# Attention scores of a cross-attention layer: heads in 32-row tiles of TensorE, or operands stacked through DRAM for one product per head

### Which function is being tuned?

```python
Q = _split_heads(query @ Wq.T + bq, B, LQ)       # 16 x 16 heads x 512 x 32
K = _split_heads(key @ Wk.T + bk, B, LK)
V = _split_heads(value @ Wv.T + bv, B, LK)
scores = jnp.einsum('bhqd,bhkd->bhqk', Q, K) / np.sqrt(HD)
scores = jnp.where(mask[:, None, :, :] == 0, jnp.float32(-1000000000.0), scores)
attn = jax.nn.softmax(scores, axis=-1)
ctx = jnp.einsum('bhqk,bhkd->bhqd', attn, V)
out = ctx.transpose(0, 2, 1, 3).reshape(B, LQ, H) @ Wo.T + bo
x = out + query
mu = jnp.mean(x, axis=-1, keepdims=True)
var = jnp.mean(jnp.square(x - mu), axis=-1, keepdims=True)
return (x - mu) / jnp.sqrt(var + EPS) * ln_g + ln_b
```

### What was edited?

The high and low parts of a tile of Q or K are written to one buffer each, stored to DRAM, and loaded back so that each head has its own 96 partitions by 512 columns: high, low, high for Q and high, high, low for K. One product over 96 rows then gives a head's scores for the maxima. For the shifted scores two more rows are added, the two parts of the maxima on the Q side and -1 on the K side, so that one product over 98 rows gives the scores less the maxima. The `minus`/`max_rows` product is gone. The exponential of two heads can start when their two products are done (`scored` counts twice in a unit). K and Q tiles move to earlier places in the order of tiles, there is one more unit before the first, and slots of weights (3 to 2), raw input (8 to 7) and context (6 to 5) are fewer. The first half of an output tile is no longer cut into 32-column products.

```diff
-START = -14
+START = -15
-KS, QS, PS, CS, RAW, WS = 4, 3, 4, 6, 8, 3
+SS, PS, CS, RAW, WS = 3, 3, 5, 7, 2
+KEPT = 4
+STACKED = 3 * FULL
+ROWS_IN = 2 * FULL
...
-    SLOT = {0: ("V", 0, 3), 1: ("K", 0, 3), 2: ("O", -1, 0), 3: ("Q", 0, 3),
-            4: ("O", -1, 1), 5: ("O", -1, 2), 6: ("O", -1, 3), 7: ("K", 1, 0),
-            8: ("Q", 1, 0), 9: ("V", 1, 0), 10: ("K", 1, 1), 11: ("Q", 1, 1),
-            12: ("K", 1, 2), 13: ("V", 1, 1), 14: ("V", 1, 2), 15: ("Q", 1, 2)}
+    SLOT = {0: ("K", 0, 3), 1: ("Q", 0, 3), 2: ("O", -1, 0), 3: ("O", -1, 1),
+            4: ("O", -1, 2), 5: ("K", 1, 0), 6: ("Q", 1, 0), 7: ("O", -1, 3),
+            8: ("K", 1, 1), 9: ("Q", 1, 1), 10: ("V", 1, 0), 11: ("K", 1, 2),
+            12: ("Q", 1, 2), 13: ("V", 1, 1), 14: ("V", 1, 2), 15: ("V", 1, 3)}
...
+    def stack_group(self, y):
+        g, k = divmod(y + 8, NC)
+        return g if k == 0 and 0 <= g < GROUPS else None
...
+            def keep_halves(tile):
+                g, i = tile[1] * NG + tile[2], PLAN.qk[tile]
+                done = (q_stacked if tile[0] == "Q" else k_stacked)
+                if g >= KEPT:
+                    sp.wait_ge(done[(g - KEPT) % SS], STACKED * ((g - KEPT) // SS + 1))
+                kept = stack_scratch[0 if tile[0] == "Q" else 1, g % KEPT]
+                sp.wait_ge(hi_out, i + 1)
+                sp.dma_start(kept[0], qk_hi[:, :].bitcast(FP32)).then_inc(halves_kept, FULL)
+                sp.wait_ge(lo_out, i + 1)
+                sp.dma_start(kept[1], qk_lo[:, :].bitcast(FP32)).then_inc(halves_kept, FULL)
+
+            def stack(kind, g):
+                if g >= SS:
+                    sp.wait_ge(scored, 2 * NC * (g - SS + 1))
+                elif g == 2:
+                    sp.wait_ge(wk_scratch, 2 * FULL)
+                sp.wait_ge(halves_kept, 2 * FULL * (PLAN.qk[kind, g // NG, g % NG] + 1))
+                dst, done = (q_stack, q_stacked) if kind == "Q" else (k_stack, k_stacked)
+                kept = stack_scratch[0 if kind == "Q" else 1, g % KEPT]
+                for part, src in enumerate((0, 1, 0) if kind == "Q" else (0, 0, 1)):
+                    sp.dma_start(
+                        dst[part * D:(part + 1) * D, g % SS * HG:(g % SS + 1) * HG, :].bitcast(FP32),
+                        kept[src].rearrange("(h d) n -> d h n", d=D)).then_inc(done[g % SS], FULL)
...
             for y in range(START, END):
+                if PLAN.stack_group(y) is not None:
+                    stack("K", PLAN.stack_group(y))
+                    stack("Q", PLAN.stack_group(y))
...
+                tile = PLAN.tile(y - 1)
+                if tile and tile[0] in "QK":
+                    keep_halves(tile)
...
             def exp(u, wave):
-                act.wait_ge(scored, u + 1)
+                act.wait_ge(scored, 2 * u + wave + 1)
...
-            def scores(y, wave):
...
-                for part, (a, b) in enumerate(((0, 0), (1, 0), (0, 1))):
-                    for h in (2 * wave, 2 * wave + 1):
-                        if item:
-                            rows_h = slice(h * D, (h + 1) * D)
-                            mm = nc.tensor.matmul(
-                                ring[:, (n + h % 2) % 2],
-                                q[rows_h, g % QS, a, c * P:(c + 1) * P],
-                                k[rows_h, g % KS, b, :], start=part == 0, stop=part == 2)
...
-            def subtract_maxima(y):
...
+            def score(y, h):
...
+                if n >= 2:
+                    pe.wait_ge(ring_free, n - 1)
+                if c == 0 and h == 0:
+                    pe.wait_ge(q_stacked[g % SS], STACKED * (g // SS + 1))
+                    pe.wait_ge(k_stacked[g % SS], STACKED * (g // SS + 1))
+                at = g % SS * HG + h
+                nc.tensor.matmul(ring[:, n % 2], q_stack[0:3 * D, at, c * P:(c + 1) * P],
+                                 k_stack[0:3 * D, at, :], start=True,
+                                 stop=True).then_inc(ring_filled, 1)
+
+            def shifted_scores(u, wave):
+                if not 0 <= u < UNITS:
+                    return
+                g, kc = divmod(u, NC)
+                if kc == 0 and wave == 0:
+                    pe.wait_ge(max_loaded[g % SS], ROWS_IN * (g // SS + 1))
+                    if g == 0:
+                        pe.wait_ge(minus_ones, 1)
+                pe.wait_ge(seeded, 2 * u + wave + 1)
+                for h in (2 - 2 * wave, 3 - 2 * wave):
+                    at = g % SS * HG + h
+                    mm = nc.tensor.matmul(exp_banks[:, h],
+                                          k_stack[0:3 * D + 2, at, kc * P:(kc + 1) * P],
+                                          q_stack[0:3 * D + 2, at, :], start=False, stop=True,
+                                          skip_group_check=True)
                 mm.then_inc(scored, 1)
...
-                    if kind == "O" and half == 0:
-                        for d in range(0, P, D):
-                            nc.tensor.matmul(proj_bank[d:d + D, 0], a[:, d:d + D], b, start=m == 0,
-                                             stop=False)
-                        continue
...
             for y in range(START, END):
                 prologue(y)
-                scores(y, 0)
+                shifted_scores(y, 0)
+                score(y, 0)
+                score(y, 1)
                 if PLAN.tile(y - 1):
                     projection(PLAN.tile(y - 1), 1)
-                scores(y, 1)
-                if 0 <= y < UNITS:
-                    subtract_maxima(y)
+                shifted_scores(y, 1)
+                score(y, 2)
+                score(y, 3)
```

More of the change, by code:

```diff
@@ L121, in xattn_program @@
     w_scratch = nc.dram_tensor("w_scratch", (2 * NG, P, 2, NK, P), FP32, kind="Internal").ap()
+    stack_scratch = nc.dram_tensor("stack_scratch", (2, KEPT, 2, P, L), FP32, kind="Internal").ap()
     max_scratch = nc.dram_tensor("max_scratch", (2, HG, 2, HG, NC, D), FP32, kind="Internal").ap()
@@ L135, in xattn_program @@
         raw = sb("raw", [P, RAW, L])
-        q = sb("q", [P, QS, 2, L], FP32R)
-        k = sb("k", [P, KS, 2, L], FP32R)
-        max_rows = sb("max_rows", [P, 2, L], FP32R)
+        q_stack = sb("q_stack", [P, SS * HG, L], FP32R)
+        k_stack = sb("k_stack", [P, SS * HG, L], FP32R)
+        qk_hi, qk_lo = sb("qk_hi", [P, L], FP32R), sb("qk_lo", [P, L], FP32R)
         maxes = sb("maxes", [P, 2, HG, NC])
@@ L199, in xattn_program @@
         max_stored = sem("max_stored")
-        max_loaded = [sem(f"max_loaded{n}") for n in range(2)]
+        max_loaded = [sem(f"max_loaded{n}") for n in range(SS)]
+        halves_kept, minus_ones = sem("halves_kept"), sem("minus_ones")
+        q_stacked = [sem(f"q_stacked{n}") for n in range(SS)]
+        k_stacked = [sem(f"k_stacked{n}") for n in range(SS)]
         tail_done, tail_biased = sem("tail_done"), sem("tail_biased")
@@ L276, in _ @@
             load_weight(WqT, probs[:, 1], wq_loaded)
-            for t in range(NK):
+            for t in range(NK - 1):
                 load_raw(0, 1, t)
@@ L284, in _ @@
                 sp.dma_start(dst[:, :], src).then_inc(consts_loaded, FULL)
+            load_raw(0, 1, NK - 1)
+            def keep_halves(tile):
[20 more added lines that the diff above has]
+                        kept[src].rearrange("(h d) n -> d h n", d=D)).then_inc(done[g % SS], FULL)
             def move_maxes(g):
@@ L288, in move_maxes @@
                 if g >= 2:
-                    sp.wait_ge(max_loaded[g % 2], 2 * FULL * (g // 2))
-                    sp.wait_ge(scored, NC * (g - 1))
+                    sp.wait_ge(max_loaded[(g - 2) % SS], ROWS_IN * ((g - 2) // SS + 1))
+                if g >= SS:
+                    sp.wait_ge(scored, 2 * NC * (g - SS + 1))
                 sp.dma_start(max_scratch[g % 2].rearrange("b a h c i -> (b a h c) i"),
@@ L294, in move_maxes @@
                 for part in range(2):
+                    row = q_stack[3 * D + part:3 * D + part + 1, g % SS * HG:(g % SS + 1) * HG, :]
                     sp.dma_start(
[L296 to L299, removed]
+                        row.bitcast(FP32).rearrange("p h (c b i) -> p (h c) b i", c=NC, b=HG),
+                        max_scratch[g % 2, :, part:part + 1].rearrange("b a h c i -> a (h c) b i")
+                    ).then_inc(max_loaded[g % SS], FULL)
             for y in range(START, END):
+                if PLAN.stack_group(y) is not None:
+                    stack("K", PLAN.stack_group(y))
+                    stack("Q", PLAN.stack_group(y))
                 if PLAN.max_group(y) is not None:
                     move_maxes(PLAN.max_group(y))
-                if y == -8:
+                if y == -10:
+                    scratch(0, (ctxT[:, 0:NG], k_stack[:, 2 * HG:3 * HG].bitcast(FP32)), wk_split,
+                            wk_scratch)
+                tile = PLAN.tile(y - 1)
+                if tile and tile[0] in "QK":
+                    keep_halves(tile)
+                if y == -9:
```

(113 more changed lines are left out.)

10 lines of the change are left out of this document (3 added, 7 removed).

### Where does the old version spend its time?

How to read it: one execution, slowest core, us unless ns; L and a number is a source line. 1 busy time by engine, 2 the same in 40 slices (tenths; PEclk the granted TensorE clock), 3 DMA queues, 4 the chain that set the end, 5 groups by cost and what they waited for, 6 DMA issues and landing times.

```text
span 1825.4 us, 35936 instructions
## 1 busy us (share of the span) xinstructions
PE 1744.5 (96%) x13556; PEld 870.1 (48%) x13556; DVE 1147.2 (63%) x2836; ACT 1346.8 (74%) x1537; POOL 1287.9 (71%) x836
## 2 busy tenths in 40 slices
PE   5879999999999999999999999999999999999987
PEld 3535455454544545454454545545454454545432
DVE  5646666666666676666667566666666666666643
ACT  2377787777878778787877878777787877778664
POOL 2175686868778687776868767776876868777574
PEclk9989999999999999999999999999999999999978
DMA  8122132222223223222313313232321322321101
GB/s 317 59 94 89 43 117 72 90 105 89 87 78 112 77 88 106 78 83 89 118 60 100 106 59 106 72 110 84 100 97 58 118 71 89 105 66 52 56 8 64
DMA packets 87258, 163.02 MB, mean 89 GB/s; under 512 B 25648, under 2 KB 25648, under 8 KB 87088
## 3 DMA queue, kind: packets, MB, share of 16 engines
q1 hardware_dynamic: 87088, 160.74, 26.1%
HBM read 138.68 MB, written 22.02 MB: 88 GB/s over the span
## 4 chain that ended last, share of the span: by engine, by line
PE 79%; ACT 8%; DVE 7%; issue 5%; DMA 0%; SPq 0%; POOL 0%; DVEq 0%; ACTq 0%; POOLq 0%
PE proj_bank L877 35%; PE ring L768 20%; PE ctx_bank L801 9%; PE proj_bank L874 6%; DVE ring L597 4%; PE ring L821 4%; PE exp_banks L786 3%; ACT probs L480 2%; ACT q L500 2%; ACT exp_banks L454 2%; PE exp_banks L777 1%; ACT k L500 1%; PE ring L830 1%; ACT c_hi L514 1%; PE exp_banks L911 1%
## 5 line engine op out<-in xcount | busy, mean ns | idle before, releaser
L597 DVE CUSTOM_DVE_ANT_0 ring<-ring,bias 128x512 f32<-128x512 f32 x1024 | 687.0, 712 | 382.2 <-PE ring L768 381.8
L480 ACT ACTIVATE probs<-exp_banks 128x1024 f32<-128x1024 f32 x512 | 522.5, 1021 | 223.4 <-PE exp_banks L786 223.4
L454 ACT CAST exp_banks<-biasT 128x1024 f32<-128x1024 bf16 x512 | 520.6, 1017 | 23.7 <-ACT probs L480 0.7
L768 PE MATMUL ring<-k,q 32*128 32x512 f32 x3072 | 498.3, 428 | 16.7 <-DVE maxes L597 10.2
L777 PE MATMUL exp_banks<-q,k 32*128 32x512 f32 x3072 | 501.4, 430 | 3.5 <-ACT exp_banks L454 3.5
L768 PEld LDWEIGHTS ring<-k,q 32*128 32x128 f32 x3072 | 249.6, 184 | 281.4 <-DVE maxes L597 140.0
L372 POOL TENSOR_TENSOR total<-total,probs 128x2048 f32<-128x2048 f32 x63 | 289.0, 4588 | 89.5 <-ACT probs L480 87.4
L372 POOL TENSOR_TENSOR total<-probs 128x2048 f32<-128x2048 f32 x63 | 289.4, 4593 | 52.4 <-ACT probs L480 52.4
L380 POOL TENSOR_TENSOR total<-total,probs 128x1024 f32<-128x1024 f32 x126 | 298.9, 2394 | 9.0
L801 PE MATMUL ctx_bank<-probs,v 128*32 128x512 f32 x2048 | 281.2, 622 | 0.6 <-DVE ctxT L656 0.6
L777 PEld LDWEIGHTS exp_banks<-q,k 32*128 32x128 f32 x3072 | 251.4, 186 | 16.4 <-ACT exp_banks L454 11.5
(11 more groups left out here) (81 smaller groups left out, 2095.4 us busy)
## 6 DMA issues: line engine op xcount, KB each, us to landing
w_tile<-w_scratch SPq DMA_DIRECT2D x125, 512.0 KB, 4.0
raw<-cT_dram SPq DMA_DIRECT2D x64, 256.0 KB, 4.8
raw<-xT_dram SPq DMA_DIRECT2D x64, 256.0 KB, 4.2
raw<-mask_dram SPq DMA_DIRECT2D x64, 256.0 KB, 2.8
rows<-x_dram SPq DMA_DIRECT2D x64, 256.0 KB, 3.2
out_dram<-rows SPq DMA_DIRECT2D x64, 256.0 KB, 2.0
max_rows<-max_scratch SPq DMA_DIRECT2D x128, 8.0 KB
probs<-WkT_dram SPq DMA_DIRECT2D x1, 1024.0 KB, 5.5
```

The source lines that it names most:

```text
L454: nc.scalar.copy(exp_banks[:, 2 - 2 * wave:4 - 2 * wave, :], biasT[:, kc:kc + 1, :].to_broadcast([P, 2, L])).then_inc(seeded, 1)
L480: nc.scalar.activation(probs[:, u % PS, 2 - 2 * wave:4 - 2 * wave, :], exp_banks[:, 2 - 2 * wave:4 - 2 * wave, :], ACT.Exp).then_inc(exps, 1)
L597: nc.vector.tensor_tensor_reduce(out=ring[:, n % 2], in0=ring[:, n % 2], in1=bias[:, c], scale=1.0, scalar=LOWEST, op0=ALU.subtract, op1=A ...
L768: mm = nc.tensor.matmul(ring[:, (n + h % 2) % 2], q[rows_h, g % QS, a, c * P:(c + 1) * P], k[rows_h, g % KS, b, :], start=part == 0, stop= ...
```

### What were the times without the change?

| | before |
|---|---|
| median of three runs | 1825.4 us (1824.36 to 1828.56) |
| profiled execution, its time and span | 1827.31 us, 1825.4 us |
| granted TensorE clock, mean | 0.982 |
| busy share: VectorE, ScalarE, GpSimd | 63%, 74%, 71% |
| chain that ended last: PE, ACT, DVE, issue | 79%, 8%, 7%, 5% |
| maximum of one head's 128 queries (L597), VectorE | 712 ns, and 141 ns for the accumulator read |
| instructions on TensorE | 13556 |
| a load of 256 KB of raw input, issue to landing | 4.8 us (cT), 4.2 us (xT) |
| a load of 512 KB of weights, issue to landing | 4.0 us |
| a store of 256 KB of output, issue to landing | 2.0 us |

### What did the forecast say?

TensorE was taken to bound the kernel where the change acts. From 1825 us, 102 us saved and 16 us given back (about 6 for one more unit, some 10 of new waits) gave 1739 us, range 1700 to 1800 us.

### What happened to the run time?

The kernel now needs 4.0% less time.

| | before | after |
|---|---|---|
| median of four runs | 1827.0 us (1824.4 to 1828.9) | 1754.2 us (1753.2 to 1756.1) |
| ratio after / before | | 0.9604, 95% interval 0.9587 to 0.9621 |
| span of the profiled execution | 1825.4 us | 1751.4 us |
| granted TensorE clock, mean | 0.982 | 0.982 |
| first exponential starts at | 77.1 us | 97.8 us |

The kernel is 72.8 us faster. These medians are of four runs each; the table before the change gives the first three of them. The two starts of the exponential on ScalarE split the span into prologue, body and tail: the prologue grew by 20.7 us, the body (255 steps from the first exponential to the last) shrank from 1721.5 to 1627.5 us, by 94.0, and the tail went from 26.8 to 26.1 us.

The account below looks back on a forecast made before the run.

Parts of the forecast that it names:

- Step 1: Where the change acts, TensorE bounds the kernel: busy for 96% of the span, with 79% of the chain of waits its work.
- Step 2: Two stretches between projection products in each unit shrink to 1.38 and 1.26 us, saving 0.40 us in each of 256 units, 102 us.
- New waits in the body: Some 10 us given back, since ScalarE and VectorE have less slack in units that also hold casts or row sums.
- Step 3: The exponential starts earlier, easing its 179 us of waiting for TensorE, but that is off the path.
- Step 4: Before the first unit, one more unit is given back, about 6 us.
- Step 5: DMA traffic doubles, adding 164 MB to 161 MB; the share goes from 26% to about 53% and should stay hidden.
- The rival: Stacks come late for the scores: 3 us in each of 64 groups costs 192 us, about 1930 us; chance of slower 0.13.

### Why was the prediction right, and which terms it mis-sized?

The prediction was 1739 us, range 1700 to 1800, faster; measured are 1754.2 us, 72.8 us less than before.

**The main cause.** TensorE changes the shape of its tiles less often. The old kernel put 32-row score products between 128-row projection products twice in each unit. A change of shape lengthened the product on each side of it by about 0.1 us. This is the old timeline behind the last projection product ahead of the scores, which starts at 931.50 us; in a round, two products into `ring` and two into `exp_banks` start within 0.03 us:

```profile
931.82 0.50 PE L768 MATMUL ring<-k,q 32*128 32x512 f32 x2
932.15 0.40 PE L768 MATMUL ring<-k,q 32*128 32x512 f32 x2
932.38 0.39 PE L768 MATMUL ring<-k,q 32*128 32x512 f32 x1
932.73 0.50 PE L877 MATMUL proj_bank<-wv_lo,c_hi 128*128 128x512 f32 x1
```

The next projection product starts at 933.07 us. The projection product ahead of the scores took 0.32 us, the first round 0.33, the last round 0.35 and the first projection product behind it 0.34, where 0.23 is the rule. In the second wave the projection product ahead (0.33) and the first round (0.34) were longer too. The new kernel has one product more per unit (eight in place of six rounds of scores and one of the maxima), but they have the shape of the projection: six starts by about 0.1 us less and one of 0.23 us more make 0.41 us in this unit. With the four products for the maxima cut back from 96 to 32 rows, and nothing else changed, the kernel took 1886.8 us: 132.6 us more for a shape, with the number of products, their columns and their order the same.

The Trainium skill, page "TensorEngine Tiling (Array Packing)", section "Key Properties", says that changing the tiling mode, and not just the tile, drains TensorE. The trace agrees: the starts lie about 0.33 us apart around a change and 0.23 elsewhere. The same page's "Theoretical Speedup" lets a dimension of 32 gain up to 4 times by tiles. Here four row tiles did share a round, and yet eight full products of 96 or 98 rows beat the seven rounds, since three products of parts fill the rows that the tiles had been there to fill.

**Step 1, TensorE bounds the body: right.** TensorE is busy for 94% after the change, and ScalarE waits 282 us for it.

**Step 2, 0.40 us saved per unit, 102 us: right in size, with two terms counted wrong.** The two stretches of a unit were forecast at 1.38 and 1.26 us and measured 1.39 and 1.24. The first came out right partly by luck. The prediction read the old 1.57 us as one projection product and three rounds, up to the first projection product behind them; the old timeline has two projection products in it, up to the second. For after the change it then put 5 starts of 0.23 us plus at most 0.2 for changes of shape; the timeline has 6 starts of 0.23 us and no change in that stretch. From the first exponential to the last the kernel saved 94.0 us, 0.37 us a unit and not 0.40; the units with an output tile won less than the unit that the forecast was read from.

**New waits in the body, 10 us forecast: they did not come.** TensorE's idle time there is 45.9 us before and 46.1 after. The forecast of 102 less 10, 92 us, meets the 94.0 because a saving that was put 8 us too high and waits that were not there nearly cancel.

**Step 3, the earlier start of the exponential is off the path: right, but fragile.** With ScalarE's wait and order as in the old kernel, all else new, it took 1759.1 us, 4.9 more. With the wait alone put back it took 2260.4 us, since ScalarE then emptied the projection bank too late, and TensorE stood idle 322 us more. The finer wait is worth almost nothing by itself, and the new place of the evacuation can't do without it.

**Step 4, about 6 us for the prologue: the term that was mis-sized.** It was 20.7 us. The prediction had counted one unit more, and the way of the first tiles through DRAM and the order of the queue at nothing. The first score product started 2 us behind the low part of the first Q tile before, and 22 us behind it after. Up to it TensorE waits 16.5 us for loads that it did not wait for before, 13.6 of them for the weights of the third and fourth projection tile and 2.9 for the first stack. The queue is nearly full there: in the first 100 us it moved 25.2 MB in place of 17.6, at a share of 79% in place of 48%. At the 400 GB/s that its full slices show, 7.6 MB are 19 us, an estimate. Asking for the weights of the third and fourth tile 3 to 5 us earlier, without waiting for the split weights, did not make them land earlier and gave nothing (1755.7 us). Issuing the first stack ahead of 2 MB of other stores as well brought the first score product from 53.3 to 49.9 us and the time to 1750.9 us, 4.8 less, the low end of what I expected; it then followed on the fourth tile, whose weights still landed at 46 us. So the queue's order is shown as a part. Of the rest, the added bytes are argued from the sum, and the cut from three slots of weights to two and the added tile ahead of the first score product were not tried by themselves: how the 20.7 us split among them stays open.

TensorE's granted clock was lower there too, 0.83 in the first 100 us and not 0.95. Between 24.0 and 28.6 us it was 0.50 (the 1.2 GHz level), with the products of the first Q tile 0.43 us apart and not 0.23; the old kernel had that in its first Q tile as well. A fill of two rows of the K stack with -1 took VectorE 5.2 us, and TensorE stood 4.8 us for the maxima behind it. It was not in the prediction's sum either, but from the first score product to the first exponential the two kernels differ by 1.0 us only.

**Step 5, the doubled traffic stays hidden: right, at a higher share.** I forecast 53% and it was 64.9%; the bytes added were 168 MB, not 164. Without the stack loads behind the third group, 96 MB of them, the kernel took 1752.2 us, 2 us less. The rival, 3 us of waiting in each of 64 groups, did not come: TensorE waited once for a stack, 2.9 us in the prologue.

### What carries over to other kernels?

Price row and column tiles with the changes between shapes, read from the distance of starts in the timeline: here a round of four small products cost 0.23 us, and each change between it and full products about 0.2 us more. Where several products of parts are added over a short contraction, stacking the parts along the rows can give the same sum in one full product. A detour through DRAM that is hidden in the body can show in the prologue: look at the queue's share there, and at what stands ahead of the first transfer that TensorE waits for.

### What did the runs show of the hardware that I had not expected?

- A change of tile shape costs on both sides. Around a pair of 32-row products between full ones, the pair ahead took 0.56 us in place of 0.46, the pair itself 0.66 in place of 0.47, and the product behind 0.35 in place of 0.23: 0.41 us for a change and back.
- The loads that stack, each from rows of 2 KB in DRAM onto 32 partitions, took more of the DMA engines per byte. Taking out 96 MB of them lowered the share by 25.0 points of 1751 us, which is 4.6 us of 16 engines per MB. All traffic of the kernel before (161 MB at 26.1% of 1825 us) took 3.0 us per MB. These are worked out from shares; the rate of such a load by itself was not measured, nor whether the partitions or the order of the rows make the difference.
- VectorE filled 2 partitions by 6144 float32 in 5.18 us, 0.84 ns for each element of a partition, though it wrote 48 KB in all:

```profile
69.33 5.18 DVE L632 MEMSET k_stack<- 2x6144 f32 x1 [1.34 <-issue]
```
